# A four-block attention chain on one core: first block with keys masked by head instead of weights, and its first two groups in an order written out by hand

## The chip, the cores and the metric

The kernel runs on one core of one Trainium2 chip. The metric is the time of one execution on the device in microseconds. A profile of one execution shows what its engines did: TensorE (PE, with its weight loads as PEld), VectorE (DVE), ScalarE (ACT), GpSimd (POOL), and the queue of SyncE (SP) that issues the transfers.

## The reference, cut to what matters

x is 8 sequences of 256 tokens, 128 wide; ctx is 8 sequences of 64 tokens, 64 wide. Four blocks follow one another: a cross attention with 16 heads, a gate and a read mask; a cross attention with one head; a decoder of six layers (self attention with 16 heads of 64, cross attention, feed forward); a last cross attention. The change is in the first block and in what stands beside it:

```python
logits = jnp.einsum('bld,od->blo', hidden_states, ent_w)[..., 0] + ent_b[0]
aw = jax.nn.softmax(logits, axis=-1)
entropy = -jnp.sum(aw * jnp.log(aw + 1e-09), axis=-1)
read_mask = entropy > ENTROPY_THRESHOLD
q = jnp.einsum('bld,ed->ble', hidden_states, Wq)   # 16 heads of 8
k = jnp.einsum('bmd,ed->bme', memory_keys, Wk) + pos
v = jnp.einsum('bmd,ed->bme', memory_vectors, Wv)
attn = jax.nn.softmax(jnp.einsum('bhld,bhmd->bhlm', q, k) * scale, axis=-1)
memory_output = jnp.einsum('ble,oe->blo', attn_out, Wo)
h1 = jax.nn.silu(jnp.einsum('blf,gf->blg', gate_in, gate_w1) + gate_b1)
gate = jax.nn.sigmoid(jnp.einsum('blg,og->blo', h1, gate_w2) + gate_b2)
enhanced = _layernorm(hidden_states + gate * memory_output, ln_scale, ln_bias)
return jnp.where(read_mask[:, None, None], enhanced, hidden_states)
```

## The kernel before, in words

The 2048 tokens are 4 groups (g) of 4 tiles (i) of 128 tokens. schedule() writes one list of steps, and each engine walks that list and issues its part of each step in that order, with semaphores between them. So the order of the list is the order of every engine's queue: an instruction that waits holds all that stand behind it on its engine. Layers are numbered from -1 (the first block) to 5.

The list has a head and a main phase. The main phase is a loop over 384 units (a unit is one sequence and one pair of heads of the self attention of one layer), two at a time. Its first step is the scores ("sc", 0, 0), line 860. Between its steps chains of smaller steps are strewn in, one step a tick: the cross attention, the feed forward and the layer norms of the groups before. Of the first block the groups 2 and 3 run as such chains in the main phase. The head holds all that has to be done before the first unit: transfers, entropy and read mask (ent, eg), gate (og), splitting of weights (sw, wv), the padding masks of all 8 pairs of tiles (sm_a on GpSimd, line 1572, and sm_b on VectorE, lines 1284 and 1286), and the groups 0 and 1 of the first block.

The scores of the first block are one matmul of 128 tokens by 512 columns (8 heads by 64 keys), with both operands split into a high and a low part (lines 619 to 621). Before, the left operand is x itself (tn_hi, tn_lo). The right operand C holds the query weights of one head times the keys: wm masks the weights by head (lines 1273 and 1557), and cm multiplies them by the keys kT0, 16 matmuls of 128x128 for half a group (line 706). ScalarE casts the result to C_hi (line 1046), and VectorE subtracts to C_lo (line 1279).

For each tile VectorE takes the maximum (line 1313) and subtracts it (1317) from two banks, ScalarE takes the exponential (1075), VectorE sums (1323) and inverts (1325), GpSimd multiplies (1582), TensorE transposes (ct, 755), ScalarE copies (1080), TensorE multiplies by the values (co, 765; these, Vp, come from vt, line 732, copied by 1293 and 1070), and VectorE adds the gated result to x (1335). In the groups 0 and 1 two buffers for the scores take turns (cwork and pt). After four tiles come a layer norm (h_a to h_d; line 1397 writes t), the second block (q1_a to q1_h), and the layer norm ahead of the self attention (ln_a to ln_d), which ends with the low part of the new tokens (line 1616). From that and the split weights the queries and keys of the first pair of heads are made (qk, qe, ql), and "sc" begins.

## Time and profile before

| | |
|---|---|
| median of 3 runs | 2725.8 us (2720.23 to 2726.27) |
| the profiled execution's own time | 2723.24 us |
| its span, first to last instruction | 2720.9 us |
| busy: PE, DVE, ACT, POOL | 94%, 81%, 71%, 55% |
| mean granted TensorE clock | 0.972 |

The profile is one execution. Busy times overlap, since the engines run side by side. A clock of 1.00 is the full granted clock, 0.50 is half of it. An engine's share of busy time is a mean over stages that have different limits, so the head and the main phase are read apart.

### The profile page before, as it was taken

What the parts mean: (1) busy time and instruction counts of PE and PEld (TensorE: products, weight loads), DVE (VectorE), ACT (ScalarE), POOL (GpSimd) and SP (SyncE); (2) the same over time, 40 slices, a digit from 0 to 9 for tenths busy, and PEclk for the clock granted to TensorE, in tenths of its full rate; (3) what the DMA queues carried; (4) which work ended last, traced back from release to release, by engine and by line L of the source; (5) the groups of instructions that cost most, each with busy time, mean ns of one, the idle gap of its engine ahead of it and who ended that gap; (6) DMA issues with size and microseconds to landing.
All of it is one profiled execution on the core that took longest, in us unless ns stands there. A gap on an engine that the chain in (4) does not pass through costs nothing.

```text
span 2720.9 us, 55638 instructions
## 1 busy us (share of the span) xinstructions
PE 2546.9 (94%) x20402; PEld 2052.3 (75%) x20402; DVE 2206.4 (81%) x6495; ACT 1928.3 (71%) x5180; POOL 1493.3 (55%) x1576
## 2 busy tenths in 40 slices
PE   5678989999999999999999999999999999999975
PEld 3557767877877877887787787787787787787754
DVE  3767888888888888888888888888888888888873
ACT  3346767777777777777777777877877777776752
POOL 4334555565565665555665565665556565564442
PEclk7789999999999999999999999999999999999987
DMA  3000000000000000000000000000000000000000
GB/s 105 16 1 17 9 14 13 1 29 14 1 27 1 2 28 14 2 26 1 1 33 10 2 26 2 1 33 10 2 26 1 10 25 17 10 2 5 1 5 8
DMA packets 20463, 37.36 MB, mean 14 GB/s; under 512 B 2208, under 2 KB 9248, under 8 KB 20064
## 3 DMA queue, kind: packets, MB, share of 16 engines
q1 hardware_dynamic: 20192, 33.79, 3.9%
q8 instruction: 164, 2.69, 0.4%
q14 instruction: 107, 0.88, 0.1%
HBM read 32.74 MB, written 1.05 MB: 12 GB/s over the span
## 4 chain that ended last, share of the span: by engine, by line
PE 61%; DVE 29%; POOL 5%; ACT 2%; issue 2%; DMA 0%; SPq 0%; POOLq 0%; DVEq 0%
PE ps L891 8%; PE ps L860 8%; PE ps L872 8%; DVE work L1454 8%; DVE lnbuf L1371 6%; PE ps L765 5%; PE ps L619 5%; PE ps L621 4%; PE ps L620 4%; PE ps L905 4%; PE ps L755 4%; PE ps L938 3%; PE ps L929 3%; DVE qk_lo L1433 2%; DVE C_lo L1279 2%; POOL work L1641 2%
## 5 line engine op out<-in xcount | busy, mean ns | idle before, releaser
L1641 POOL TENSOR_TENSOR work<-work,rden 128x512 f32<-128x512 f32 x768 | 783.3, 1042 | 318.9 <-DVE rden L1460 318.7
L1145 ACT ACTIVATE work<-work,nmx 128x256 f32<-128x256 f32 x1536 | 761.8, 500 | 141.5 <-DVE nmx L1454 141.0
L1454 DVE CUSTOM_DVE_ANT_0 work<-ps,maskb,rowscale 128x256 f32<-128x256 f32 x1536 | 634.9, 479 | 59.3 <-PE ps L860 58.4
L1577 POOL TENSOR_TENSOR cwork<-cwork,cmx 128x1024 f32<-128x1024 f32 x94 | 179.0, 1904 | 426.1 <-DVE cmx L1311 426.1
L872 PE MATMUL ps<-ident,work 128*128 128x128 f32 x3072 | 404.9, 276 | 1.1 <-POOL work L1641 1.0
L872 PEld LDWEIGHTS ps<-ident,work 128*128 128x128 f32 x3072 | 344.0, 141 | 78.1 <-issue 63.4
L891 PE MATMUL ps<-pt,V 128*64 128x256 f32 x3072 | 374.5, 386 | 2.5 <-DVE Vp L1293 1.6
L1582 POOL TENSOR_TENSOR cwork<-cwork,crec 128x1024 f32<-128x1024 f32 x106 | 202.0, 1906 | 220.2 <-DVE crec L1325 220.2
L1131 ACT CAST qk_hi<-ps 128x512 fp32r<-128x512 f32 x384 | 220.0, 590 | 143.9 <-PE ps L621 131.5
L1464 DVE COPY pt<-ps 128x512 f32<-128x512 f32 x384 | 257.6, 676 | 76.0 <-PE ps L872 69.9
L1145 ACT ACTIVATION_READ_ACCUMULATOR work<-work,nmx 128x1 f32 x1536 | 291.1, 190 | 0.0
L891 PEld LDWEIGHTS ps<-pt,V 128*64 128x64 f32 x3072 | 203.9, 137 | 111.8 <-DVE Vp L1293 1.8
L1433 DVE TENSOR_TENSOR qk_lo<-ps,qk_hi 128x512 fp32r<-128x512 f32 x384 | 249.6, 678 | 22.7 <-ACT qk_hi L1131 22.4
L1151 ACT COPY pt<-ps 128x512 f32<-128x512 f32 x384 | 223.6, 582 | 49.9 <-PE ps L872 49.3
L860 PE MATMUL ps<-qk_hi 64*128 64x256 f32 x1536 | 245.4, 311 | 7.6 <-DVE qk_lo L1433 4.3
L765 PEld LDWEIGHTS ps<-Vp,cpt 128*128 128x128 f32 x1792 | 221.4, 196 | 13.8 <-issue 3.8
L765 PE MATMUL ps<-Vp,cpt 128*128 128x128 f32 x1792 | 224.4, 279 | 2.2 <-ACT cpt L1080 2.1
L860 PE MATMUL ps<-qk_lo,qk_hi 64*128 64x256 f32 x1536 | 222.0, 279 | 0.0
L860 PE MATMUL ps<-qk_hi,qk_lo 64*128 64x256 f32 x1536 | 221.3, 278 | 0.0
L905 PE MATMUL ps<-wo,oT 128*128 128x128 f32 x1536 | 205.4, 277 | 2.3 <-ACT oT L1155 2.3
L1371 DVE TENSOR_SCALAR lnbuf<-t,mv 128x128 f32<-128x128 f32 x288 | 181.4, 691 | 28.3 <-POOL mv L1595 28.3
L860 PEld LDWEIGHTS ps<-qk_hi 64*128 64x128 f32 x1536 | 150.5, 186 | 69.7 <-issue 54.7
(212 smaller groups left out, 5208.4 us busy)
## 6 DMA issues: line engine op xcount, KB each, us to landing
wo<-in_wo SPq DMA_DIRECT2D x12, 256.0 KB, 2.7
stage<-in_cqT SPq DMA_DIRECT2D x6, 512.0 KB, 3.3
stage<-in_co SPq DMA_DIRECT2D x6, 512.0 KB, 3.4
w<-in_w SPq DMA_DIRECT2D x12, 256.0 KB, 2.9
stage<-in_wv SPq DMA_DIRECT2D x5, 512.0 KB, 5.2
stage<-in_wq SPq DMA_DIRECT2D x10, 256.0 KB, 3.7
stage<-in_wk SPq DMA_DIRECT2D x10, 256.0 KB, 3.4
wo<-in_mask SPq DMA_DIRECT2D x8, 256.0 KB, 2.7
```

The lines of the kernel that those rows point to most:

```text
L765: m = pe.matmul(ps[:, 0:DM], cpt[:, 128 * hp:128 * hp + 128], Vp[:, i // 2, hp, :], start=hp == 0, stop=hp == NHP - 1)
L860: m = pe.matmul(pair[h][:, 256 * a:256 * a + 256], ql[p, hp % 2, 0, q], kl[p, hp % 2, 1, k], start=i == 0, stop=i == 2)
L872: m = pe.transpose(ps[:, 256 * kt + 128 * a:256 * kt + 128 * a + 128], P4[:, a, h, 128 * kt:128 * kt + 128], ident[:, :])
L891: m = pe.matmul(ps[64 * h:64 * h + 64, SEQ * b:SEQ * b + SEQ], V[:, 2 * b + kt, e], T[:, 512 * h + 256 * kt:512 * h + 256 * kt + 256], sta ...
L905: m = pe.matmul(ps[:, c], oT[:, c], wo[:, hp, :], start=hp == 0 and a == 0, stop=hp == NHP - 1 and a == GT - 1)
L1145: e = act.activation(P4[:, a, h, :], P4[:, a, h, :], ACT.Exp, bias=nmx[:, x, c:c + 1], scale=-1.0, accum_out=den[:, x, c:c + 1])
L1151: act.copy(T_of(l, u)[:, 0:512], banks.at("tu", l, u, 0)[:, :]).then_inc(up("act_tu", l, u), 1)
L1371: k = dve.tensor_scalar(lnbuf[:, j, 128 * c:128 * c + 128], t[:, GT * g + c, :], mv[:, x, c, 0:1], mv[:, x, c, 1:2], ALU.subtract, ALU.mult)
L1433: dve.tensor_tensor(qk_lo[:, hp % 2, i, :], ps[:, :], f(qk_hi[:, hp % 2, i, :]), ALU.subtract).then_inc(up("dve_qk", l, g, hp, i), 1)
L1454: k = dve.tensor_tensor_reduce(P4[:, a, h, :], ps[:, 256 * a:256 * a + 256], maskb[:, n, :], rowscale[:, n:n + 1], BIG, ALU.add, ALU.min, ...
L1464: dve.tensor_copy(T_of(l, u)[:, 512:1024], banks.at("tu", l, u, 1)[:, :]).then_inc(up("dve_tu", l, u), 1)
L1641: pool.tensor_tensor(P4[:, a, :, :], P4[:, a, :, :], r, ALU.mult).then_inc(up("pool_nm", l, u, a), 1)
```

## The change

What it does, part by part:

- C_hi and C_lo of a group are now the keys themselves, split once (kh), each multiplied by a mask of its head: two instructions on VectorE (C_hi) and two on GpSimd (C_lo), of 128x1024 each (ck). cm and its casts are gone from the four groups of the first block. The left operand is the query Wq x (q0): one matmul of 128x512 a group, cast by ScalarE and subtracted by VectorE.
- The masking of the output weights (wm) is one instruction on VectorE and one on GpSimd, of 128x1024 each.
- The order of the head is a string of letters, each of which takes the next step of one chain. In the groups 0 and 1 three buffers take turns (cwork, pt, work). The results of group 0 wait in one bank and are gated together (cg).
- The gate works on two groups at a time, in both halves of the partitions.
- Of the 8 padding masks 2 are made in the head and 6 in the main phase. A unit waits for the mask of its own sequence alone. The second pair of heads (qk 1) and the first values (v) come behind the first scores.
- Transfers are issued in another order, x in four pieces; the raw masks land in G and the output weights are loaded in the head. The bias of the second block is added ahead of its result (q1_b) and not behind it.

```diff
-            yield from folded(l, g)
+            yield [("ck", g)]
+            yield []
...
     def self_mask():
-        for i in range(NT // 2):
+        for i in range(2, NT // 2):
             yield [("sm_a", i)]
             yield [("sm_b", i)]
+            yield []
...
-    add("kv")
-    for g in range(NG):
-        add("tn_x", g)
...
-    back.start(cross(-1, 0, 2))
-    back.start(self_mask())
-    tick(14)
-    back.start(cross(-1, 1, 2))
...
+    def first_tiles(g, *j):
+
+        def ended(i):
+            yield [("ct", -1, g, i)]
+            yield [("co", -1, g, i, *j)]
+
+        for i in range(GT):
+            yield [("cs", -1, g, i)]
+            yield [("ce", -1, g, i)]
+            if i:
+                yield [("cn", -1, g, i - 1)]
+            if i > 1:
+                yield from ended(i - 2)
+        yield [("cn", -1, g, GT - 1)]
+        yield from ended(GT - 2)
+        yield from ended(GT - 1)
+
...
+    head = dict(
+        k=pieces(("begin",), ("k0",), ("wm",), ("kh",), ("ck", 0)),
+        x=pieces(*[("q0", g) for g in range(NG)]),
+        h=pieces(("h0", 0), ("h0", 1), ("vt", -1, 0, 0), ("vt", -1, 0, 1)),
+        w=pieces(("kv",), ("vw",)),
+        e=pieces(("ent",), ("eg_a",), ("eg_b",), ("eg_c",), ("eg_d",)),
+        o=gate_chain(),
+        t=first_tiles(0),
+        g=joined(pieces(("cg", 0, j0)), (piece for piece in first_and_second(0, j0) if piece)),
+        u=joined(pieces(("ck", 1), ("vt", -1, 1, 0), ("vt", -1, 1, 1)), first_tiles(1, j1, before1), first_and_second(1, j1)),
+        s=pieces(("sw", 0, 0), ("sw", 0, 1), ("wv", 0, 0), ("wv", 0, 1)),
+        m=pieces(("sm_a", 0), ("sm_b", 0), ("sm_a", 1), ("sm_b", 1)))
+    for letter in "kkkkkwxxhhhthttxtttetottetttttxeoeottotoommstteootuwomgssmguuguguugusuugguuguguguguugguggguguuguu":
+        plan.extend(next(head[letter]))
+    for letter in "kxhweotgsm":
+        assert next(head[letter], None) is None, letter
...
+    back.start(head["u"])
...
+            qk(1, "qk", "qe", "ql")
+            for n in range(GT):
+                v(0, 0, n)
             back.start(cross(-1, 2, 4))
+            back.start(self_mask())
         tick()
...
+            if (l, g) in ((-1, 0), (-1, 1)):
+                return (cwork[:, :], pt[:, 1, :], work[:, 3, :])[(GT * g + i) % 3]
...
+        def masked(par):
+
+            dst = WMo[:, 1024 * par:1024 * par + 1024].rearrange("p (h d) -> p h d", h=NHP)
+            return (dst, small("wo0T").unsqueeze(1).to_broadcast([128, NHP, DM]),
+                    hmask[:, par:H0:2].unsqueeze(2).to_broadcast([128, NHP, DM]))
+
+        def head_keys(C, k, g, par):
+
+            return (C[:, :, 1:3, :] if par else C[:, :, 0:4:3, :],
+                    f(k)[:, 128 * g:128 * g + 128].rearrange("p (b k) -> p b k", b=2).unsqueeze(1).to_broadcast([128, NHP, 2, NCTX]),
+                    hmask[:, par:H0:2].unsqueeze(2).unsqueeze(3).to_broadcast([128, NHP, 2, NCTX]))
+
+        def co_bank(l, g, i):
+
+            return banks.at("co", l, g)[:, DM * i:DM * i + DM] if (l, g) == (-1, 0) else banks.at("co", l, g, i)[:, 0:DM]
 
...
+            def q0(g):
+                ps, before = banks.take("q0", g, free=("dve_tx", g))
+                on.wait_ge(*at(*before))
+                on.wait_ge(*at("ld_xT" + str(g)))
+                pe.matmul(ps[:, :], small("wq0T"), xT[:, tok(g)], start=True, stop=True).then_inc(up("pe_q0", g), 1)
...
+            def og_x(p):
+                ps, before = banks.take("gx", p, free=("dve_sl", p, 1), hold=True)
+                on.wait_ge(*at(*before))
+                for i in range(2):
+                    on.wait_ge(*at("ld_xT" + str(2 * p + i)))
+                    m = pe.matmul(ps[64 * i:64 * i + 64, :], small("g1x"), xT[:, tok(2 * p + i)], start=True, stop=True)
+                m.then_inc(up("pe_gx", p), 1)
...
+            def kh():
+                on.wait_ge(*at("dve_k0"))
+                act.copy(k_hi, kT0).then_inc(up("act_kh"), 1)
...
+            def q0(g):
+                on.wait_ge(*at("pe_q0", g))
+                act.copy(tn_hi[:, tok(g)], banks.at("q0", g)[:, :]).then_inc(up("act_tx", g), 1)
...
+            def ck(g):
+                on.wait_ge(*at("act_kh"))
+                if g:
+                    on.wait_ge(*at("pe_cs", -1, g - 1, GT - 1, 1))
+                for par in range(2):
+                    dst, k, h = head_keys(C_hi, k_hi, g, par)
+                    dve.tensor_tensor(dst, k, h, ALU.mult).then_inc(up("dve_ck", g, par), 1)
...
+            def cg(g, j):
+                on.wait_ge(*at("pe_co", -1, g, GT - 1))
+                for i in range(GT):
+                    gated(g, i, j)
...
-                on.wait_ge(*at("dve_sm", NT // 2 - 1, 1))
-                on.wait_ge(*at("pool_tx", NG - 1))
+                on.wait_ge(*at("dve_sm", 2 * g + b, 1))
+                on.wait_ge(*at("dve_tx", NG - 1))
...
+            def ck(g):
+                on.wait_ge(*at("dve_kh"))
+                if g:
+                    on.wait_ge(*at("pe_cs", -1, g - 1, GT - 1, 1))
+                for par in range(2):
+                    dst, k, h = head_keys(C_lo, k_lo, g, par)
+                    pool.tensor_tensor(dst, k, h, ALU.mult).then_inc(up("pool_ck", g, par), 1)
...
+                sp.dma_start(ctxT[0:64, :], A["ctxT"]).then_inc(up("ld_in", by=16), 16)
+                sp.dma_start(hmask[:, :], A["hmask"]).then_inc(up("ld_in", by=16), 16)
                 sp.dma_start(hTf[:, 0:n_small], A["small"]).then_inc(up("ld_in", by=16), 16)
-                sp.dma_start(ctxT[0:64, :], A["ctxT"]).then_inc(up("ld_in", by=16), 16)
-                sp.dma_start(ctxT[64:128, :], A["ctxT"]).then_inc(up("ld_in", by=16), 16)
-                sp.dma_start(hmask[:, :], A["hmask"]).then_inc(up("ld_in", by=16), 16)
+                for g in range(NG):
+                    sp.dma_start(xT[:, tok(g)], A["xT"][:, tok(g)]).then_inc(up("ld_xT" + str(g), by=16), 16)
```

On TensorE, at the start of the program, the rows ahead of the first scores read so before (ident is the identity, H the folded values, hT the small weights, stage the masked query weights, C the keys by head):

```order
L668 MATMUL ps<-work,hT 64x512
L718 MATMUL ps<-Vp,hT 64x512 x4
L676 MATMUL ps<-hT,work 128x1 x4
L668 MATMUL ps<-work,hT 64x512
L676 MATMUL ps<-hT,work 128x1 x4
L706 MATMUL ps<-hT,stage 128x128 x16
L732 MATMUL ps<-H,ctx_u 128x512 x4
L619 MATMUL ps<-C_hi,tn_hi 128x512
```

And this is all that now stands ahead of the same scores on TensorE:

```order
L665 MATMUL ps<-pt,hT 128x512
L677 MATMUL ps<-pt,hT 128x512 x2
L671 MATMUL ps<-work,hT 128x512 x2
L765 MATMUL ps<-Vp,hT 64x512 x4
L779 MATMUL ps<-H,ctx_u 128x512 x2
L657 MATMUL ps<-C_hi,tn_hi 128x512
```

Entropy, gate and the folding are gone from in front of the scores, and two query matmuls (L671) have come there.

On VectorE, among the tiles of group 0, these rows stood behind the second tile's subtraction before (csum is a tile's sum, rowscale the padding mask's):

```order
L1323 TENSOR_REDUCE csum<-cwork 128x16
L1325 RECIPROCAL crec<-csum 128x16
L1284 TENSOR_REDUCE rowscale<-maskb 128x2
L1286 TENSOR_SCALAR rowscale<-rowscale 128x2
L1313 TENSOR_REDUCE cmx<-ps 128x8
```

Now there stand, behind the third tile's subtraction, the entropy and the gate's start:

```order
L1271 COPY V<-hT 128x1 x8
L1312 TENSOR_REDUCE V<-pt 64x8
L1314 TENSOR_SCALAR V<-V 64x8
L1319 TENSOR_SCALAR V<-ps,cols 64x4 x2
L1408 TENSOR_REDUCE csum<-pt 128x16
L1410 RECIPROCAL crec<-csum 128x16
L1278 TENSOR_SCALAR V<-ps,cols 8x256
```

The masks have left this place, and what ran ahead of the tiles now runs between them.

On GpSimd, where the head ends, the rows were (tn_lo ends the head, rden normalizes a unit):

```order
L1616 TENSOR_TENSOR tn_lo<-lnbuf,tn_hi 128x512
L1641 TENSOR_TENSOR work<-work,rden 128x512 x8
L1634 TENSOR_TENSOR t<-t,rows 128x512
L1641 TENSOR_TENSOR work<-work,rden 128x512 x2
L1582 TENSOR_TENSOR cwork<-cwork,crec 128x1024
```

and are now:

```order
L1715 TENSOR_TENSOR tn_lo<-lnbuf,tn_hi 128x512
L1656 TENSOR_TENSOR C_lo<-stage,hmask 128x8x2x64
L1656 TENSOR_TENSOR C_lo<-stage,hmask 128x8x128
L1671 TENSOR_SCALAR maskb<-G 128x512
L1740 TENSOR_TENSOR work<-work,rden 128x512 x2
```

The keys of group 2 and a padding mask stand ahead of the first unit's normalization.

## Rows read from the trace of the kernel before

**Rows 1.** The page's part 1: busy time and share of the span.

```profile
PE 2546.9 (94%) x20402; PEld 2052.3 (75%) x20402; DVE 2206.4 (81%) x6495; ACT 1928.3 (71%) x5180; POOL 1493.3 (55%) x1576
```

**Rows 2.** Stretches: width, PE, PEld, DVE, ACT, POOL busy; clock, DMA share, GB/s.

```profile
66.10:115.40 49.30, 27.07 (x160) 23.21 (x160) 38.20 (x68) 14.56 (x23) 19.22 (x16) 0.78 0.09 27
115.40:159.70 44.30, 25.61 (x139) 21.34 (x139) 25.37 (x57) 12.34 (x21) 16.49 (x20) 0.73 0.00 1
...
166.90:350.00 183.10, 167.59 (x1346) 136.46 (x1346) 146.47 (x439) 122.23 (x335) 80.98 (x91) 0.95 0.03 10
350.00:1000.00 650.00, 627.76 (x5133) 507.65 (x5133) 548.50 (x1633) 492.49 (x1342) 383.33 (x399) 0.99 0.04 12
```

**Rows 3.** The timeline's milestones: start, length, engine, line, operation, idle before.

```profile
6.48 2.07 PE L627 MATMUL ps<-pt,hT 64*128 64x512 f32 x2 [6.48 <-DMA ctx_u<-in_ctx_pairs]
...
66.18 0.69 DVE L1313 TENSOR_REDUCE cmx<-ps 128x8 f32<-128x512 f32 x1
...
114.83 0.49 DVE L1397 SCALAR_TENSOR_TENSOR t<-t,rinv,lnbuf 128x256 f32<-128x256 f32 x1
...
158.33 1.30 POOL L1616 TENSOR_TENSOR tn_lo<-lnbuf,tn_hi 128x512 fp32r<-128x512 f32 x1
...
166.87 0.38 PE L860 MATMUL ps<-qk_hi 64*128 64x256 f32 x2
```

**Rows 4.** Transfers of the first 60 us: issues, size, us to landing.

```profile
hT<-in_small SPq DMA_DIRECT2D x1, 513.0 KB, 3.6
```

**Rows 5.** The timeline of TensorE in the first 20 us.

```profile
8.35 3.62 PE L631 MATMUL ps<-pt,hT 64*128 64x512 f32 x4
```

**Rows 6.** TensorE's groups of the first 60 us: count, busy, mean ns.

```profile
L718 PE MATMUL ps<-Vp,hT 128*64 128x512 f32 x8 | 5.0, 1022 | 0.0
```

**Rows 7.** VectorE's groups from 66.1 to 115.4 us: count, busy, mean ns.

```profile
L1313 DVE TENSOR_REDUCE cmx<-ps 128x8 f32<-128x512 f32 x11 | 7.5, 685 | 5.0 <-PE ps L621 4.9
L1286 DVE TENSOR_SCALAR rowscale<-rowscale 128x2 f32<-128x2 f32 x5 | 5.9, 1177 | 0.2
L1317 DVE TENSOR_TENSOR cwork<-ps,cmx 128x512 f32<-128x512 f32 x6 | 4.2, 692 | 0.2
L1293 DVE COPY Vp<-ps 64x512 f32<-64x512 f32 x5 | 3.5, 690 | 0.8 <-PE ps L732 0.7
L1284 DVE TENSOR_REDUCE rowscale<-maskb 128x2 f32<-128x512 bf16 x5 | 3.2, 638 | 0.0
...
L1279 DVE TENSOR_TENSOR C_lo<-ps,C_hi 128x512 fp32r<-128x512 f32 x4 | 2.6, 680 | 1.8 <-ACT C_hi L1046 1.8
```

**Rows 8.** The stretch of entropy, gate and weight masking, columns as in rows 2.

```profile
18.90:48.00 29.10, 17.35 (x56) 9.58 (x56) 13.42 (x48) 7.08 (x16) 7.93 (x11) 0.63 0.09 26
```

**Rows 9.** VectorE's groups of that stretch: weight masking and the gate.

```profile
L1256 DVE SCALAR_TENSOR_TENSOR work<-ps,V,work 64x256 f32<-64x256 f32 x8 | 3.5, 471 | 11.5 <-ACT work L1035 11.5
L1273 DVE TENSOR_SCALAR Vp<-hT,hmask 128x128 f32<-128x128 f32 x12 | 2.5, 271 | 0.0
L1273 DVE TENSOR_SCALAR stage<-hT,hmask 128x128 f32<-128x128 f32 x12 | 2.5, 278 | 0.0
```

**Rows 10.** GpSimd's groups of the first 300 us: the padding masks.

```profile
L1572 POOL TENSOR_SCALAR maskb<-wo 128x512 bf16<-128x512 int32 x8 | 15.4, 1923 | 1.7 <-DMA wo<-in_mask 1.7
```

**Rows 11.** The timeline: two links of the second block on TensorE.

```profile
115.46 1.08 PE L782 MATMUL ps<-ident,t 128*128 128x128 f32 x4 [6.94 <-DVE t L1397]
...
117.31 2.05 PE L790 MATMUL ps<-hT,wq 128*128 128x512 f32 x2 [0.77 <-ACT hT L1113]
```

**Rows 12.** The timeline: GpSimd and VectorE at one time, and VectorE alone.

```profile
137.24 1.90 POOL L1582 TENSOR_TENSOR cwork<-cwork,crec 128x1024 f32<-128x1024 f32 x1 [6.41 <-DVE crec L1325]
```

```profile
137.69 1.80 DVE L1420 TENSOR_TENSOR hT<-hT,crec 128x128 f32<-128x128 f32 x2
...
186.68 0.49 DVE L1420 TENSOR_TENSOR hT<-hT,crec 128x128 f32<-128x128 f32 x2
```

**Rows 13.** The timeline: the first of four half foldings in the main phase.

```profile
168.99 1.95 PE L706 MATMUL ps<-hT,stage 128*128 128x128 f32 x16
...
175.67 2.89 PE L706 MATMUL ps<-hT,stage 128*128 128x128 f32 x16
```

More of the change, by code:

```diff
@@ L342, in schedule, with pieces @@
-    back.start(self_mask())
-    tick(14)
-    back.start(cross(-1, 1, 2))
-    while ("ln_d", 0, 0, 0) not in {step[:4] for step in plan}:
-        tick()
+    def pieces(*chain):
+        return iter([[piece] for piece in chain])
+    def first_tiles(g, *j):
[12 more added lines that the diff above has]
+        yield from ended(GT - 1)
@@ new lines, in joined, with gate_chain @@
+    def joined(*chains):
+        for chain in chains:
+            yield from chain
+    def gate_chain():
+        yield [("og_a",)]
+        for p in range(2):
+            yield [("og_x", p)]
+        for p in range(2):
+            yield [("og_s", p)]
+            yield [("og_r", p)]
+        yield [("og_g",)]
+        yield [("og_m",)]
+    j0, before0 = ln.take("dve_hd", 0, 3)
+    j1, before1 = ln.take("dve_hd", 1, 3)
+    head = dict(
[10 more added lines that the diff above has]
+        m=pieces(("sm_a", 0), ("sm_b", 0), ("sm_a", 1), ("sm_b", 1)))
```

288 lines of the change are left out of this document (137 added, 151 removed).

## The prediction

> **What bounds the kernel now.** I read the busy times first: TensorE is busy for 94% of the span [rows 1]. But that is a mean of two regimes, which the table of stretches shows [rows 2]. From 350 to 1000 us TensorE is busy 627.8 of 650 us at clock 0.99, so there it is the bound. In the head it is not: from 66.1 to 115.4 us it is busy 27.1 of 49.3 us and VectorE 38.2; from 115.4 to 159.7 us they are busy 25.6 and 25.4 of 44.3 us, so nothing is full there and a chain of waits sets the time. The timeline gives the milestones [rows 3]: the inputs are there at 6.5 us; VectorE takes the first maximum of a score at 66.2; the first tokens of group 0 are written until 115.3 (114.83 and 0.49); the low part of the tokens for the first layer is ready at 159.6; the first unit's scores start at 166.9. The main phase follows this start with its own 384 units, so each microsecond off the 166.9 comes off the whole, unless the main phase has to take over work. I therefore work out the four stretches of the new head and then what the main phase gains and loses.
>
> **Stretch A, to the first maximum (66.2 us now).** What is removed from the front: the entropy and gate work, over half of which is waiting (VectorE is busy 13.4 of 29.1 us from 18.9 to 48.0 [rows 8]), the weight splits, and the folding. What stays ahead of the scores: the wait for small weights, which took 3.6 us from the issue [rows 4]; it is now third in the queue, issued at about 1.9 us (estimate from the two issues ahead of it), so it lands at 5.5. Then TensorE has one key matmul, two for the second block, two query matmuls and four half ones for the values. Two matmuls of 512 columns took 3.62 us in the first 12 us, with pieces 0.86 us apart [rows 5]: some 1.7 us each, five make 8.5. The four for the values took 5.0 us [rows 6]. That ends at 19.0; half of the values' matmuls (1.0) and the first half of the scores (0.7) give 20.7. The other inputs are ready by then: on VectorE keys 0.7, weight mask 1.3, low part 0.7 and two key masks 2.6 end near 13; GpSimd's two key masks, at 1.9 each like its row of 1024 elements [rows 12], near 14, or near 17 if they take turns (below). **A: 20.7.**
>
> **Stretch B, to group 0's tokens (49.1 us now).** VectorE is the fullest, so its work is listed. Now 38.2 us [rows 2]. Out go five mask steps, 5.9 + 3.2, and four C_lo, 2.6 [rows 7]. In come: one more maximum (0.7), two more subtractions (1.4) and three more value copies (2.1), because two tiles of group 1 and all copies now fall in here [rows 7]; the entropy and gate work, 13.4 of stretch 18.9 to 48.0 less the 24 weight masks (5.0) and half of the gate's eight products (1.6, since four now do both halves) [rows 8, 9], with 1.7 for the copies and the second mask's products outside that stretch: 8.5; two key masks at 1.25 (bounds: 0.69, the row of half the size, and 1.9, GpSimd's for the same size): 2.5; two low parts of queries, 1.4; two mask steps of 0.64 and 0.8 to 1.2: 2.9 to 3.6. Sum 38.2 - 9.1 - 2.6 + 4.2 + 8.5 + 2.5 + 1.4 + 2.9 = 46.0. Idle time was 49.3 - 38.2 = 11.1 us. The third buffer takes the wait of a tile for its buffer away, but the gate now waits for the entropy matmuls behind it in TensorE's queue; I take 8 us, from bounds 0 and 11. **B: 54**, which is no shorter than now: this stretch is filled, not cut. It ends at 74.7.
>
> **Stretch C, to the tokens' low part (44.3 us now).** VectorE has 25.4 us. Group 1's layer norm and read mask and two of its tiles' scores leave (8.3 by the same rows): 17.1. The chain through the second block and the layer norm, without waiting, has some twenty links between 0.4 and 2 us: transposes 1.08 and the query 2.05 at a low clock [rows 11], the end 1.30 [rows 3]; I add them to 18.4. So C lies between 18.4 (all else hidden) and 35.5 (nothing hidden). The tiles of group 1 stand between the links in every queue; I take 28. It ends at 102.7.
>
> **Stretch D, to the first scores (7.2 us now).** Only one pair of heads stands ahead, not two and four values. From the row of the low part to the second subtraction took 4.3 us. The first scores start at **107.0**, so the head gives 166.9 - 107.0 = 59.9 us.
>
> **The main phase.** Gone behind the old start: four half foldings of the groups 2 and 3, 1.95 and 2.89 us the first two, the later two 1.95 each: 8.7 us of TensorE [rows 13]. In a stretch where TensorE is busy 167.6 of 183.1 us [rows 2] that counts nearly in full. Added: transposes and products of group 1's last tiles, some 3 us of TensorE. Six padding masks: 1.92 us each on GpSimd, 11.5 [rows 10], hidden by its idle time (81 of 183 us busy) except where one stands ahead of a unit's normalization; and 0.64 + 1.18 us each on VectorE [rows 7], 10.9, where VectorE is busy 146.5 of 183.1. Of these I take 4 us on the path (bounds 0 and 10.9). The key masks of two groups replace eight C_lo subtractions of 0.68 (5.4 us) by four of 1.25 (5.0) on VectorE, an even trade; GpSimd's 7.6 us are hidden, again unless a unit's normalization is behind them.
>
> The two engines also get in each other's way. A small product of VectorE took 0.25 us each alone (0.49 for two) and 1.80 for two when it met GpSimd's multiplication, and ended with it [rows 12]. The pairs of key masks are issued on both engines at once. I take 3 us for these waits in the main phase; the bounds are 0 and four waits of a GpSimd instruction, 7.6. The Trainium skill, "SBUF — State Buffer", on the separate sides of SBUF, states that a VectorE instruction with two SBUF inputs and a GpSimd instruction that reads SBUF exclude one another for a whole instruction; by that rule the upper bound is the right one, and the row agrees with it.
>
> Main phase: -8.7 + 3 + 4 + 3 = +1.3. Sum against the profiled execution: 2723.2 - 59.9 + 1.3 = 2664.6 us. The median of the runs lies 2.6 above that execution, so the forecast on the scale of the median is **2667 us**.
>
> **The rivals.**
> - *The queues fit better than I allow.* B's idle time is 2, C is 22, and the masks hide in the main phase: 2667 - 6 - 6 - 6 = 2649. For it: three buffers, and VectorE with 17.1 us of work in C. Against it: the low clock of the head, 0.73 and 0.78 [rows 2], which stretches every TensorE link. Chance 0.15.
> - *The new order blocks.* One instruction that waits holds its engine: entropy behind tiles, sums behind the second block. C stays at 35.5 or more and B's idle time at 11, with the masks fully on the path: 2667 + 7.5 + 3 + 7 = 2684, up to 2700 if stretch C keeps its 44.3. For it: TensorE idled 18.7 us in C now, and the links are the same. Chance 0.14.
> - *The key masks take turns.* Each VectorE mask waits for a GpSimd one, in the head too (four waits of 1.9, against none in my sum) and in the main phase (7.6 against 3), and the next units wait with it: 2667 + 7.6 + 4.6 = 2679. Chance 0.10. The rule named above is what would make it so.
> - *Slower than before.* The masking instructions read two broadcast operands over four dimensions, which no row shows. Five of GpSimd's (one weight mask, two for each of two groups) lie in the head. If such an instruction took over 13.9 us and not 1.9 (59.9 / 5 = 12 more), the gain would be gone, and the two groups of the main phase would add 48. The nearest row, with one broadcast operand, is 1.90. Chance 0.02.
> - *No change*, since the main phase would start late for another cause, such as the output weights or the padding masks not being there: they are loaded in the head with tens of microseconds to spare. Chance 0.01.
> - My forecast, 2656 to 2678: 0.58.
>
> **How the numbers follow.** The forecast's own range comes from B (46 to 57) and C (23 to 33) and not from the sum of all bounds. For 8 in 10 I reach into the first rival and the second: 2650 to 2687. A measurement of this kernel tells 0.3% (8 us) from no change. Faster by more than that holds in all cases but the last two: 0.97; within it 0.01; slower 0.02.
>
> **What would show each step.** A: the first maximum at 19 to 23 us. B: the last write of group 0's tokens (now by L1493) at 70 to 79 us, VectorE over 80% busy in between. C: the low part (L1715) at 97 to 108 us. D: the first unit's scores at 101 to 113 us. Main phase: no matmul of 128x128 from the keys, and about the same time from the first scores to the end as the 2554.0 us now (2720.9 - 166.9), within 9 us. GpSimd's key mask at 1.9 to 2.5 us each. I would be wrong if VectorE sat idle in B for over 15 us, if C stayed near 40, or if the main phase grew by over 10 us.

## The result, and the profile after

The changed kernel takes **2674.2 us** (median of 4 runs, 2672.9 to 2675.4), the kernel before 2724.8 (4 runs, 2720.2 to 2726.3). The ratio is 0.9819, with a 95% interval of 0.9807 to 0.9831: faster by 1.8%. The forecast was 2667 with a range of 2650 to 2687: the measured time lies 7 us above it, inside the range. The profiled execution of the changed kernel took 2673.8 us, its span is 2671.8.

The page's first part, to be read beside [rows 1] (busy time, share of the span, instructions):

```profile
PE 2522.2 (94%) x20284; PEld 2027.1 (76%) x20284; DVE 2200.9 (82%) x6466; ACT 1918.6 (72%) x5162; POOL 1503.3 (56%) x1573
```

TensorE's share is again 94%; the shares don't tell where 49 us of span went. The timeline's milestones do, beside [rows 3] (start, length, engine, line, operation):

```profile
19.23 0.69 DVE L1398 TENSOR_REDUCE cmx<-ps 128x8 f32<-128x512 f32 x1
...
80.90 0.48 DVE L1493 SCALAR_TENSOR_TENSOR t<-t,rinv,lnbuf 128x256 f32<-128x256 f32 x1
...
107.46 1.27 POOL L1715 TENSOR_TENSOR tn_lo<-lnbuf,tn_hi 128x512 fp32r<-128x512 f32 x1
...
111.84 0.39 PE L920 MATMUL ps<-qk_hi 64*128 64x256 f32 x2 [1.40 <-DVE qk_lo L1530]
```

First maximum at 19.2 us (66.2 before), group 0's tokens written until 81.4 (115.3), the tokens' low part at 108.7 (159.6), the first unit's scores at 111.8 (166.9). The head gave 55.0 us, and the rest of the span takes 2671.8 - 111.8 = 2560.0 us where it took 2554.0.

The table of stretches, beside [rows 2] (width, then busy time of PE, PEld, DVE, ACT, POOL, then granted clock, DMA share, GB/s). Its rows are stretch A, stretch B, stretch C, the first units, and the stretch in which TensorE is the bound:

```profile
0.00:19.20 19.20, 13.63 (x28) 4.90 (x28) 9.07 (x9) 6.78 (x10) 7.95 (x10) 1.00 0.86 260
19.20:81.40 62.20, 39.88 (x219) 27.43 (x218) 48.32 (x99) 24.75 (x42) 27.77 (x23) 0.85 0.10 35
81.40:108.70 27.30, 21.26 (x116) 17.10 (x116) 16.42 (x38) 9.74 (x17) 13.43 (x14) 0.78 0.00 1
111.80:295.00 183.20, 160.94 (x1268) 129.48 (x1268) 153.56 (x445) 117.67 (x322) 99.74 (x103) 0.96 0.05 15
295.00:945.00 650.00, 626.96 (x5122) 507.64 (x5119) 544.60 (x1631) 487.84 (x1335) 378.50 (x399) 0.99 0.04 12
```

From 295 us on TensorE is as busy as before (627.0 of 650 us against 627.8). In the first units VectorE is busier than before (153.6 against 146.5 of some 183 us), GpSimd too (99.7 against 81.0), and TensorE does less (160.9 against 167.6).

Against the forecast: A 19.2 (20.7 forecast), B 62.2 (54), C 27.3 (28), D 3.1 (4.3), and the main phase 6.0 longer (1.3). So B and the main phase hold the whole miss. For B, the list of waits shows what VectorE waited for (waiting line, releaser, us in total, times, longest):

```profile
DVE V L1319 <- PE ps L712: 5.2, 1, 5.2
DVE rmask L1305 <- PE ps L705: 3.0, 1, 3.0
DVE work L1327 <- ACT work L1100: 2.5, 1, 2.5
DVE tn_lo L1345 <- ACT tn_hi L1083: 1.2, 1, 1.2
```

The longest is the gate's: L1319 adds the gate's bias to a small matmul, L712. What TensorE did ahead of L712 is in its timeline (in brackets: idle before, and what ended it):

```profile
31.25 5.63 PE L694 MATMUL ps<-work,V 128*8 128x256 f32 x16 [7.02 <-DVE work L1402]
36.81 0.28 PE L712 MATMUL ps<-V,hT 64*64 64x8 f32 x4
```

and in VectorE's at the same place:

```profile
29.97 0.69 DVE L1402 TENSOR_TENSOR work<-ps,cmx 128x512 f32<-128x512 f32 x1
30.58 0.57 DVE L1271 COPY V<-hT 128x1 f32<-128x1 f32 x8
...
37.14 0.47 DVE L1319 TENSOR_SCALAR V<-ps,cols 64x4 f32<-64x4 f32 x2 [5.21 <-PE ps L712]
```

The entropy's matmuls (L694) need eight copied columns (L1271, 0.57 us). These stand in VectorE's queue behind the third tile's subtractions. TensorE sits idle for 7.0 us up to 31.25, then takes 5.6 us for the entropy, and VectorE, which has meanwhile got to the gate, waits 5.2 us for the matmul behind it. The releaser printed at L694 is L1402, the instruction ahead of the copies; the copies are what it waits for. That was a theory at this point; E9 tests it.

### The profile page after: what moved, and what is told of

It reads as the page before. It is cut to its first block, busy times and chain, and to the rows that moved or that the text cites. A ratio compares the mean times of both kernels' runs of the same rounds, so it can differ in the third digit from the quotient of the medians.

```text
span 2671.8 us, 55351 instructions
## 1 busy us (share of the span) xinstructions
PE 2522.2 (94%) x20284; PEld 2027.1 (76%) x20284; DVE 2200.9 (82%) x6466; ACT 1918.6 (72%) x5162; POOL 1503.3 (56%) x1573
## 4 chain that ended last, share of the span: by engine, by line
PE 61%; DVE 29%; POOL 5%; ACT 3%; issue 2%; DMA 0%; SPq 0%; POOLq 0%
PE ps L951 8%; PE ps L920 8%; DVE work L1551 8%; PE ps L932 8%; DVE lnbuf L1467 6%; PE ps L821 5%; PE ps L657 5%; PE ps L659 5%; PE ps L658 4%; PE ps L965 4%; PE ps L806 3%; PE ps L998 3%; PE ps L989 3%; DVE qk_lo L1530 2%; DVE C_lo L1364 2%; POOL work L1740 2%
## 5 line engine op out<-in xcount | busy, mean ns | idle before, releaser
L821 PEld LDWEIGHTS ps<-Vp,cpt 128*128 128x128 f32 x1792 | 221.3, 196 | 13.3 <-issue 3.6
L821 PE MATMUL ps<-Vp,cpt 128*128 128x128 f32 x1792 | 224.9, 280 | 2.9 <-ACT cpt L1148 2.7
```

Of the source, the lines that this page charges most:

```text
L821: m = pe.matmul(ps, cpt[:, 128 * hp:128 * hp + 128], Vp[:, i // 2, hp, :], start=hp == 0, stop=hp == NHP - 1)
```

## The experiments

All variants are edits of the changed kernel and were timed against the kernel before on the same chip; that kernel's median was 2724.2 to 2725.3 us in each comparison. "First scores" and "rest" (from there to the span's end) are from each one's profile.

| kernel | median us | ratio to before, 95% interval | first scores at us | rest us |
|---|---|---|---|---|
| before | 2724.8 | | 166.9 | 2554.0 |
| changed | 2674.2 | 0.9819 (0.9807 to 0.9831) | 111.8 | 2560.0 |
| E1 old order | 2720.6 | 0.9989 (0.9981 to 0.9998) | 167.7 | 2549.9 |
| E2 masks in head | 2685.7 | 0.9860 (0.9845 to 0.9875) | 127.4 | 2554.5 |
| E3 two buffers | 2700.8 | 0.9915 (0.9901 to 0.9928) | 139.1 | 2559.9 |
| E4 keys on VectorE | 2677.2 | 0.9827 (0.9814 to 0.9841) | 111.8 | 2562.9 |
| E5 entropy first | 2688.0 | 0.9867 (0.9853 to 0.9881) | 122.7 | 2562.2 |
| E6 group 1 first | 2698.8 | 0.9905 (0.9889 to 0.9921) | 134.3 | 2563.1 |
| E7 gate late | 2673.8 | 0.9818 (0.9805 to 0.9831) | 111.8 | 2559.9 |
| E8 masks late | 2676.0 | 0.9823 (0.9810 to 0.9836) | 112.0 | 2563.3 |
| E9 early copy | 2668.0 | 0.9797 (0.9783 to 0.9810) | 106.5 | 2559.4 |
| E10 pairs ahead | 2673.2 | 0.9812 (0.9799 to 0.9825) | 114.6 | 2557.3 |
| E11 second block filled | 2672.5 | 0.9810 (0.9796 to 0.9823) | 111.2 | 2559.8 |
| E12 E9, E10, E11 together | 2669.1 | 0.9797 (0.9784 to 0.9810) | 110.1 | 2557.0 |

### E1: the new operations in the old order

```diff
-    for letter in "kkkkkwxxhhhthttxtttetottet...":
-        plan.extend(next(head[letter]))
...
+    add("begin")
+    add("k0")
+    add("kh")
+    add("kv")
+    add("vw")
+    for g in range(NG):
+        add("q0", g)
+    add("ent")
+    back.start(pieces(("eg_a",), ("eg_b",), ("eg_c",), ("eg_d",)))
+    back.start(gate_chain())
...
+    back.start(cross(-1, 0, 2))
+    back.start(self_mask())
+    tick(14)
+    back.start(cross(-1, 1, 2))
```

> The operations of the changed kernel (unfolded keys masked by head, one mask instruction for eight, the gate of two groups at a time, three buffers) written in the order of the kernel before: entropy and gate first, all padding masks in the head, two pairs of queries and the values ahead of the first unit. If the gain comes mainly from the new order, which puts tiles into the waits of the entropy and gate part, the time is 2700 to 2725 us, that is 25 us or more above the changed kernel's 2674, and the first scores start at 135 us or later. If the cheaper operations alone give most of it (rival: the order matters little, because every engine was waiting anyway), it is 2670 to 2690, with first scores below 125. I lean to the first, at about 2705.

Measured: 2720.6 us, 4 us under the kernel before. The milestones of its timeline (the same operations as above, with this kernel's line numbers):

```profile
62.39 0.69 DVE L1406 TENSOR_REDUCE cmx<-ps 128x8 f32<-128x512 f32 x1
...
113.17 0.48 DVE L1501 SCALAR_TENSOR_TENSOR t<-t,rinv,lnbuf 128x256 f32<-128x256 f32 x1
...
158.79 1.26 POOL L1723 TENSOR_TENSOR tn_lo<-lnbuf,tn_hi 128x512 fp32r<-128x512 f32 x1 [0.20 <-ACT tn_hi L1185]
...
167.73 0.38 PE L928 MATMUL ps<-qk_hi 64*128 64x256 f32 x2
```

The key masks in place of the folding, the one mask instruction for eight, the gate by twos and even the third buffer give 66.2 - 62.4 = 3.8 us up to the first maximum, and nothing by the first scores; the 4 us of the whole lie behind them, in a rest of 2549.9 us for 2554.0. Of the 50.6 us, 46.4 go away with the order. So the cheaper operations and the third buffer, in the old order, are worth 4 us. That these operations are needed too, for the new order to start its tiles this early, is an argument: no run has the new order with the old operations. The first theory held, nearer to the upper end of its 2700 to 2725 than to the 2705 I leaned to.

### E5 and E6: which part of the order

E5 sets all steps of the entropy and the gate (e, o) ahead of the first tile, and the last two query matmuls (x) ahead of them; E6 sets all of group 1's tile steps of the head (u) ahead of the second block of group 0 (g):

```diff
-    "kkkkkwxxhhhthttxtttetottetttttxeoeottotoommstteootuwomgssmguuguguugusuugg..."
+E5  "kkkkkwxxhhhhxxeeeeeoooooooootttttttttttttttttmmstttuwmgssmguug..."
+E6  "...stteootuwomssmuuuuuusuu...ugg...g"
```

> The changed kernel with one thing undone in its order: the entropy and the gate stand ahead of the first tile, as in the kernel before; group 1's tiles still stand between the steps of group 0's second block, and three buffers stay. With the whole old order the time went back to 2720.6, so this says which part of the order pays. If it is that the entropy and gate work, mostly waits when alone, is spread between tiles, the first maximum comes at 50 to 60 us, stretch B shrinks by the 10 to 14 us of that work, the first scores start at 132 to 142 us, and the time is 2694 to 2705. If the pay lies in group 1's tiles beside the second block, stretch C stays at 27 us and the whole is below 2690.

> The changed kernel, but all tile steps of group 1 that the head has stand ahead of group 0's second block and not between its steps. If the interleaving is what cut stretch C from 44.3 to 27.4 us, the two pieces of work now lie one after the other: group 0's chain alone took at least 18.4 us by the rows, and group 1's tiles' VectorE work of 8.3 us and their waits come ahead of it. The first scores then start 12 to 22 us later, and the time is 2685 to 2697. If the queues fit as well in that order, it stays within 5 us of 2674.

Measured: E5 2688.0 us, 13.8 more than the changed kernel, first scores 10.8 later. That is less than the 2694 to 2705 of its theory and on the rival's side of 2690; C stayed at 26.3 us, as the rival said, and yet B shrank, as the theory said. Both places pay. The first maximum came at 43.8 us, 24.6 later, and B shrank to 49.4 (until 93.25): of the 24.6 us that the entropy and gate take in front, 12.8 come back in B. E6 2698.8 us, 24.6 more, first scores 22.5 later, just over its theory's 2685 to 2697. E6 also shows the second block's chain with nothing beside it, from the last token (108.1 us) to the low part (129.9):

```profile
108.10:129.90 21.80, 9.45 (x30) 6.23 (x30) 5.00 (x19) 4.17 (x8) 4.78 (x9) 0.50 0.00 1
```

The chain alone takes 21.8 us, in which no engine is busy for even half the time, at granted clock 0.50, the lower of TensorE's two levels (1.2 GHz). With group 1's tiles beside it, it takes 27.3, at 0.78 (stretch C above), and 21.3 us of TensorE's and 16.4 of VectorE's work are done in it. The tiles cost 5.5 us beside the chain. Ahead of it they stretch the part from the first maximum to the last token from 62.2 to 87.8 us. Of the two pieces of the order, this is the larger. The two together are 13.8 + 24.6 = 38.4 us of the 46.4 that E1 gives back; no run says where the other 8 lie, or whether the pieces add up.

### E3: two buffers in place of three

```diff
-                return (cwork[:, :], pt[:, 1, :], work[:, 3, :])[(GT * g + i) % 3]
+                return (cwork[:, :], pt[:, 1, :])[(GT * g + i) % 2]
...
         for i in range(GT):
+            if i > 1:
+                yield from ended(i - 2)
             yield [("cs", -1, g, i)]
...
-            if i > 1:
-                yield from ended(i - 2)
```

> The changed kernel with two buffers of probabilities for groups 0 and 1 in place of three; a tile's scores now stand behind the end of the tile two before it, and nothing else changes. If the third buffer carries part of the gain, stretch B (first maximum to the last write of group 0's tokens, 62.2 us) grows by 3 to 10 us and the whole to 2678 to 2686. If VectorE's own work bounds that stretch (48.3 of 62.2 us busy), it changes by less than 3 us, 2672 to 2677. I lean to the first, at 2680.

Measured: 2700.8 us, 26.6 more, well over the 2678 to 2686 of its theory. B grew from 62.2 to 75.9 us (19.17 to 95.05) and C from 27.3 to 40.9. VectorE's wait at L1319 grew from 5.2 to 9.4 us, and its longest new wait is for the scores of the fourth tile:

```profile
53.57 0.69 DVE L1398 TENSOR_REDUCE cmx<-ps 128x8 f32<-128x512 f32 x1 [7.93 <-PE ps L659]
```

Without the third buffer a tile's scores wait for the end of the tile two before it, and since this stands in TensorE's queue, everything behind it waits too. This order and the third buffer belong together: E1 has three buffers and the old order and gains nothing, E3 has the new order and two buffers and loses half of the gain. E3 also moves a tile's scores behind the end of an earlier tile, since two buffers demand it; how much of the 26.6 us this shift alone costs, with three buffers, no run shows.

### E2, E8 and E10: what the main phase lost

E2 makes all eight padding masks in the head. E8 leaves GpSimd's part of the six in place and moves VectorE's part (L1369, L1371) to units 10 to 44. E10 sets the second pair of queries and the four value products ahead of the first unit again:

```diff
+E2:     m=pieces(*[(x, i) for i in range(NT // 2) for x in ("sm_a", "sm_b")]))
+E2  "...stteootuwomgssmguugugmmuugusummugguugmmugugugmmuuggugmmgguguummguu"
...
+E8:         for i, at_k in ((2, 10), (3, 12), (4, 28), (5, 30), (6, 42), (7, 44)):
+                if k == at_k:
+                    add("sm_b", i)
...
+E10:    for pair in range(2):
+            qk(pair, "qk", "qe", "ql")
+        for n in range(GT):
+            v(0, 0, n)
```

> The changed kernel with all eight padding masks made in the head, none in the main phase (six steps move ahead of the first unit). The theory that the masks cost the main phase its 5.9 us more than before says: main phase shorter by 4 to 8 us, the head longer by 3 to 8 us, sum within 5 us of 2674, and the offset of the unit starts against the kernel before, which grew by 15 us between units 14 and 30 and fell back to 8, is mostly gone. The rival says that the offset has another cause (the chain of group 3 running beside the units): then the main phase stays at 2560 us within 2, and the whole is 2677 to 2684, since the head only gets longer.

> The changed kernel with VectorE's part of the six padding masks in the main phase (0.67 and 0.17 us each) not in its first units but one or two units ahead of the group that needs it; GpSimd's part stays. With all masks in the head the main phase was 2554.5 us against 2560.0. If it is VectorE's 5.0 us that TensorE waits for where VectorE is nearly full, the late places (two at unit 10 to 12, the others at 28 to 44) give back 0 to 3 us: 2671 to 2674. If it is GpSimd's 1.95 us ahead of the units' normalization, nothing changes: 2674 within 1 us.

> The changed kernel, but the second pair of queries and the four value products stand ahead of the first unit, as in the kernel before. Stretch D (4.4 us from the low part of the tokens to the first scores) goes back towards 7.2 us, and the main phase no longer has that work between its first units. With the whole old order the main phase was 10.1 us shorter than in the changed kernel, of which the masks explain 5.5; if these pairs are the other part, the main phase shortens by 3 to 5 us and the head grows by 2 to 4 us, and the time is 2672 to 2676. If they cost nothing in the main phase, it is 2676 to 2678.

Measured: with the masks in the head the rest is 5.5 us shorter, 2554.5, as it was before the change. But the head is 15.6 us longer, more than the 3 to 8 expected, so the whole is 11.5 us slower. The groups of the masks in the changed kernel's first units (111.8 to 295 us) are

```profile
L1671 POOL TENSOR_SCALAR maskb<-G 128x512 bf16<-128x512 int32 x6 | 11.7, 1952 | 0.0
L1369 DVE TENSOR_REDUCE rowscale<-maskb 128x2 f32<-128x512 bf16 x6 | 4.0, 670 | 0.8 <-POOL maskb L1671 0.8
```

(count, busy us, mean ns): 1.95 us each on GpSimd and 0.67 on VectorE, where L1371 adds 0.17 each. Six of them cost 5.5 us in the main phase and 15.6 in the head, where they stand between the links of a chain. The offset of the unit starts against the kernel before also went down, though not away: at unit 28 from 17.5 us to 9.9, at unit 48 from 8.0 to 2.1. The bulge around unit 28 is there without the masks too, so it has another cause; by unit 40 it has shrunk in both, to 8.0 and 0.5.

E8 told less: 2676.0 us, 1.8 more, with a rest of 2563.3. The unit starts came 1.7 us earlier up to unit 10, and then fell behind by 1.9 at unit 16 and 3.8 at unit 48. Neither theory had that, and the 1.8 us are no more than the spread of this kernel's runs (2673.9 to 2678.3). The unit starts show that VectorE's part costs something where it stands; what of the 5.5 us is GpSimd's stays open.

E10: the rest is 2.6 us shorter, the head 2.7 longer, 2673.2 in all, which can't be told from the changed kernel. So these steps cost the same at either place.

### E4: do the two engines' key masks get in each other's way?

```diff
+                on.wait_ge(*at("dve_kh"))
+                for par in range(2):
+                    dst, k, h = head_keys(C_lo, k_lo, g, par)
+                    dve.tensor_tensor(dst, k, h, ALU.mult).then_inc(up("pool_ck", g, par), 1)
```

(on VectorE, behind the masks of the high part; GpSimd's are gone)

> The changed kernel with the low part's key masks too on VectorE: eight instructions of 128x1024 move from GpSimd to VectorE, so that the two engines no longer mask keys side by side. Each cost 1.9 us on GpSimd alone; on VectorE 1.25 us by my estimate. If the turn-taking of the two engines costs what the addition of VectorE's busy time does (it was stretched by some 4 us in the head), the time stays within 3 us of 2674. If only VectorE's work counts, it rises by four masks in the head (5 us) and four in the main phase partly hidden: 2677 to 2684. If the turn-taking was the larger cost, it falls to 2666 to 2671.

Measured: 2677.2 us, where the first two theories meet, with first scores at 111.8 as in the changed kernel and a rest 2.9 longer. The timelines say why the head didn't move. In the changed kernel the first two pairs of masks run at one time on VectorE and GpSimd; later, at 119.93, VectorE's pair runs without GpSimd's:

```profile
10.09 4.06 DVE L1358 TENSOR_TENSOR C_hi<-stage,hmask 128x1024 fp32r<-128x1024 f32 x2
...
119.93 2.35 DVE L1358 TENSOR_TENSOR C_hi<-stage,hmask 128x1024 fp32r<-128x1024 f32 x2
```

```profile
10.26 5.66 POOL L1656 TENSOR_TENSOR C_lo<-stage,hmask 128x1024 fp32r<-128x1024 f32 x2 [2.76 <-DVE stage L1341]
```

and in E4 both pairs run on VectorE:

```profile
9.96 2.35 DVE L1358 TENSOR_TENSOR C_hi<-stage,hmask 128x1024 fp32r<-128x1024 f32 x2
12.23 2.35 DVE L1362 TENSOR_TENSOR C_lo<-stage,hmask 128x1024 fp32r<-128x1024 f32 x2
```

GpSimd's pair alone took 3.76 to 3.78 us later on. Side by side the two engines took 4.06 and 5.66 us for 2.35 and 3.78 us of work: the pairs ended at 14.15 and 15.92, and 10.09 + 2.35 + 3.78 would be 16.2. They all but took turns. Four masks on VectorE alone ended at 14.58. So the help of GpSimd is worth 0.4 us on VectorE here, and its price up to the first scores is nothing: ahead of the first tile VectorE waits 1.68 us in the changed kernel, and 1.61 in E4, for TensorE's value products (L779). The expected rise of 5 us for VectorE's own work in the head was wrong for the same reason.

### E7, E9, E11 and E12: the idle time of stretch B

E7 moves the gate's first step back by three tile steps (two, says its expectation) and the entropy's second step, behind the 16 matmuls, by one. E9 puts the copies and the pooling first in VectorE's queue. E11 moves two gate steps and the two padding masks between the steps of the second block:

```diff
-E7  "...tttetottetttttx..."
+E7  "...tttettttoettttx..."
...
  E9              c.then_inc(up("dve_entw"), 1)
+                 dve.tensor_reduce(pooled, ctxT[0:64, :]...).then_inc(up("dve_og", 0), 1)
...
-E9          do = dict(ent=ent, eg_a=eg_a, eg_b=eg_b,
+E9          do = dict(begin=ent, eg_a=eg_a, eg_b=eg_b,
...
+E11 "...xeoeottotoostteotuwgssoguumgugouugmusumuggmuuguguguguguugg..."
```

> The changed kernel with the first gate step two tile steps later, so that the first matmuls of the gate stand further behind the entropy's 16 matmuls. VectorE waited 5.2 us for a tile's matmul and 3.0 us for the gate's small one in stretch B. If the place of these steps in TensorE's queue causes its 13.9 us of idle time, stretch B shortens by 1 to 5 us and the time is 2669 to 2673. If the wait only moves to the next instruction in VectorE's queue, it is within 1.5 us of 2674.

> The changed kernel; only VectorE's eight one-column copies for the entropy (0.57 us) and the two instructions that pool the context (0.67 and 0.16 us) stand first in VectorE's queue, where it idles to 7.75 us, and no longer behind the third tile's subtractions. In the trace of the changed kernel TensorE sits idle for 7.0 us up to 31.25 us for that copy, then runs the 16 entropy matmuls in 5.6 us at the low clock, and VectorE then waits 5.2 us for the matmul behind them. If that chain is the cause of stretch B's excess (62.2 us against the forecast of 54), TensorE does the entropy in its idle time, the wait of 5.2 us goes, B shortens by 4 to 7 us, and the time is 2667 to 2671. If VectorE's wait only moves to a later instruction, as it did when the gate was put later, B shortens by the moved 1.4 us at most, and the time is 2672 to 2674.

> The changed kernel with two of the gate's steps and the two padding masks that lie in stretch B moved between the steps of the second block, stretch C, where VectorE is busy 16.4 of 27.4 us. If B is bound by VectorE's work and C by its chain, B shortens by 3 to 6 us and C grows by less than 2: 2669 to 2673. If every added step between the links delays the chain by its own length, nothing is gained: 2673 to 2678.

Measured, E7: 2673.8 us, no change. VectorE reached L1319 later and waited 5.9 us there, for the same matmul:

```profile
40.42 0.47 DVE L1319 TENSOR_SCALAR V<-ps,cols 64x4 f32<-64x4 f32 x2 [5.86 <-PE ps L712]
```

The waiting instruction had been moved, and the pooling that its matmul needs had moved with it.

E9: **2668.0 us**, 6.2 less than the changed kernel, the fastest of all together with E12. First VectorE's start, then TensorE's entropy and the gate's add, in its timeline:

```profile
5.62 0.58 DVE L1271 COPY V<-hT 128x1 f32<-128x1 f32 x8 [5.62 <-DMA hT<-in_small]
...
31.06 0.46 DVE L1319 TENSOR_SCALAR V<-ps,cols 64x4 f32<-64x4 f32 x2
```

```profile
24.65 3.62 PE L694 MATMUL ps<-work,V 128*8 128x256 f32 x16
28.20 0.28 PE L712 MATMUL ps<-V,hT 64*64 64x8 f32 x4
```

TensorE's 7.0 us of idle time ahead of the entropy and VectorE's wait of 5.2 are gone, and the 16 matmuls themselves took 3.62 us in place of 5.63. A new wait came up behind them, for the scores of the fourth tile:

```profile
37.24 0.69 DVE L1398 TENSOR_REDUCE cmx<-ps 128x8 f32<-128x512 f32 x1 [2.05 <-PE ps L659]
```

The rows of the two stretches of the entropy's matmuls, of the changed kernel and of E9, show the granted clock (the third number from the end: 0.63 and 1.00):

```profile
31.20:36.90 5.70, 5.65 (x20) 1.91 (x20) 0.69 (x2) 0.55 (x1) 0.00 (x0) 0.63 0.00 0
```

```profile
24.60:28.30 3.70, 3.70 (x21) 1.46 (x20) 3.63 (x6) 1.06 (x1) 0.00 (x0) 1.00 0.00 1
```

In the changed kernel TensorE had done nothing for 7.0 us, in E9 it came straight from other matmuls. B is 56.8 us in E9 (19.71 to 76.54) and VectorE idle for 10.2 of them, against 62.2 and 13.9. Its first scores come 5.3 us earlier, so its theory held. The edit moves two things, the copies (0.57 us) that TensorE's entropy waits for, and the pooling (0.67 and 0.16 us) that the gate's L712 needs next. The waits of the changed kernel point to the copies, since there the pooling was done at 31.93, long before TensorE came to L712 at 36.81. But 1.7 us of the gain are VectorE's work, which fell from 48.3 to 46.6 in B, and what the copies alone would give was not run.

E11: 2672.5 us, 1.6 less, with a spread of runs (2671.9 to 2673.6) that overlaps the changed kernel's. B and C in it:

```profile
18.86:80.85 61.99, 39.40 (x219) 27.50 (x218) 45.14 (x94) 24.70 (x42) 24.47 (x21) 0.82 0.10 37
80.85:108.08 27.23, 21.11 (x116) 16.96 (x116) 18.84 (x43) 10.01 (x18) 15.53 (x15) 0.78 0.04 11
```

B lost 3.2 us of VectorE's work (45.1 for 48.3) and stayed at 62.0 us, where 3 to 6 less were expected: its idle time took up what the work gave, 16.9 us for 13.9, with the wait at L1319 still at 5.0. C took 2.4 us more work in the same 27.2 us. So here B's length was set by its waits and not by how much VectorE had to do, and C had room.

> Three edits together on the changed kernel: the early copies and pooling (alone 2668.0, that is 6.2 us less), two gate steps and two padding masks between the steps of the second block (alone 2672.5, 1.6 less), and the second pair of queries with the four value products ahead of the first unit (alone 2673.2, 0.9 less). If the three act on different waits, they add up: 8.7 us less, 2665.5, within 2 us. If the gate steps' gain was a part of the same wait for the entropy matmuls that the early copy already removes, it is 2667 to 2669.

Measured, E12: 2669.1 us, not faster than E9 alone. They don't add up. Its rest is 2.3 us shorter than E9's, but the first scores start 3.5 later, of which 2.7 is E10's trade; the 0.8 left is less than these runs can place. The version to keep is E9.

## Why the prediction was right, and where it was off

- **Sign and size.** Forecast 2667, measured 2674.2. The errors of the five terms (A, B, C, D, main phase) are -1.5, +8.2, -0.7, -1.2 and +4.7 us, in sum 9.5 on the span: the three small ones took back 3.4 of 12.9. On the scale of the medians 7.2 are left, because before's profiled execution lay 2.6 us under the median of its three runs on record then, and the changed kernel's only 0.4 under its own.
- **A, the first maximum: near, by terms that partly cancel.** 19.2 for 20.7. TensorE was busy without a gap from 5.57 us on, as the sum had it, and E4 confirms that the key masks have slack there. But the values' four matmuls (eight halves) took 2.0 us and not 5.0: the row of the 5.0 lay at a granted clock of 0.57 (36.5 to 40.6 us of the kernel before), and here it was 1.00. And the end was not the scores' first half, ready at 18.7, but VectorE, which had two copies of values ahead of the maximum until 19.2, a step that the sum didn't have:

```profile
14.69 2.01 PE L765 MATMUL ps<-Vp,hT 128*64 128x512 f32 x8
17.79 1.41 DVE L1378 COPY Vp<-ps 64x512 f32<-64x512 f32 x2 [1.68 <-PE ps L779]
```

- **B: the step that failed.** I took its idle time as 8 us "from bounds 0 and 11". It was 13.9, over my upper bound, which was the idle time of the same stretch before. That bound left out that the entropy brings its own waits with it when it comes in. I had named the place ("the gate now waits for the entropy matmuls behind it in TensorE's queue"), but not followed the entropy's matmuls back to what they need: a copy in VectorE's queue. E9 gives back 3.7 us of the idle time by moving that copy and the pooling. The other 2.2 us of the excess are in the waits that remain; no run takes them out. One of them is the 3.0 us for the entropy's small second matmul (L705), which stood behind a tile's matmuls that ran at a granted clock of 0.54 (51.9 to 58.7 us): its 16 of L821 took 3.78 us there and 2.05 later in B. VectorE's work was 48.3 for 46.0. Two instructions stretched beside GpSimd are 2.4 us of it, L1307 (1.73 us for 0.17, shown below) and L1282 (1.15 us for 0.34 in E7); the other terms were not measured one by one. The form of the term was wrong too: it adds an idle time to VectorE's work, and in E11 the work fell by 3.2 us and the idle time rose by 3.0.
- **C: right, in part by luck.** 27.3 for 28, but the 28 was a choice between bounds of 18.4 and 35.5, not a sum. E6 gives the cause and the price: the chain alone takes 21.8, 3.4 more than the links added up to, and the tiles beside it 5.5.
- **D: right in kind, 1.2 us too long.** 3.1 for 4.3.
- **Main phase: the sum lacked a term.** +6.0 for +1.3. I took the second pair of queries and the values out of D and did not put them in the main phase. E10 prices them at 2.6 us. The masks, of which I took 4 us, cost 5.5 by E2. With both, 1.3 + 2.6 + 1.5 = 5.4, against 6.0. The other terms have no run each. E1 has two of them together, the foldings gone and the engines' waits, without masks, second pair and group 1's tiles: its rest is 4.1 us shorter than before's, where the sum has 8.7 - 3 = 5.7.
- **The rivals.** "The key masks take turns" was right on the mechanism and wrong on the price: in the head E4 without them starts its scores at the same time, and in the main phase it is slower, not faster. Since E4 also gives VectorE more work there, it doesn't tell whether the waits of the main phase are 3 us or 7.6. "The new order blocks" came true at one place, the entropy's copy, at some 5 us and not 17. "The queues fit better" can be had in part: E9 is 2668. Nothing showed a masking instruction of unusual length: alone 1.18 us on VectorE, just under the 1.25 taken, and 1.9 on GpSimd.
- **A third buffer was worth more than I knew.** The prediction gives it half a sentence and no size; E3 makes it 26.6 us in this order, with the step that two buffers shift.
- **My signs of failure.** VectorE idle in B for over 15 us (13.9), C near 40 (27.3), main phase over 10 us longer (6.0): none came. First maximum, low part (it starts at 107.5) and first scores fell into their ranges. Three signs missed: the last write, at 80.9, was just past 70 to 79, VectorE's share in B was 78%, not over 80, and GpSimd's first two key masks took 2.8 us each, over the 1.9 to 2.5.

## What to carry to other kernels

When serial work is moved between other work, follow each of its instructions back to its inputs on every queue. The waiting matmul was seen here, but not the 0.57 us copy that fed it, which stood behind work it had nothing to do with. Putting it and the pooling first, 1.4 us of small instructions in all, gave 6.2 us. If an operand depends only on what is loaded first, prepare it first.

A chain at 21.8 us with engines under half busy (E6) is cheapest filled: the neighbour's tiles cost 5.5 us beside it. But that needs the buffers, or the first one without a free buffer stops the queue for all (E3).

Where steps are taken from one term of a sum, enter them in another in the same line.

## What the runs showed of the hardware that I had not expected

A small VectorE instruction can take ten times its time beside GpSimd. [rows 12] had shown this for a product with two inputs; here it met one with a single input of eight columns. From 57 us in the changed kernel, VectorE and GpSimd in the timeline:

```profile
59.30 0.17 DVE L1305 COPY rmask<-ps 128x8 f32<-128x8 f32 x1 [3.02 <-PE ps L705]
59.50 1.73 DVE L1307 TENSOR_SCALAR rinv<-rmask 128x8 f32<-128x8 f32 x1
61.14 2.76 DVE L1358 TENSOR_TENSOR C_hi<-stage,hmask 128x1024 fp32r<-128x1024 f32 x2
...
68.10 0.75 DVE L1371 TENSOR_SCALAR rowscale<-rowscale 128x2 f32<-128x2 f32 x1
```

```profile
57.42 3.78 POOL L1656 TENSOR_TENSOR C_lo<-stage,hmask 128x1024 fp32r<-128x1024 f32 x2
61.15 2.98 POOL L1671 TENSOR_SCALAR maskb<-G 128x512 bf16<-128x512 int32 x1
```

L1307 works on 128x8 elements like the copy ahead of it (0.17 us), takes 1.73, and ends at 61.23, when GpSimd's pair ends (61.20). E4, where GpSimd has no key masks and is idle at this place, has the same instruction at 0.17 us:

```profile
59.24 0.17 DVE L1307 TENSOR_SCALAR rinv<-rmask 128x8 f32<-128x8 f32 x1
```

In the changed kernel VectorE's masks run next, and GpSimd's mask of 1.95 us takes 2.98 beside them. Both engines lose, and the page counts the wait as busy time, so VectorE's share in B is overstated by it. The Trainium skill, "SBUF — State Buffer", section on the two separate sides of SBUF, states that VectorE and GpSimd lock a shared pair of ports for a whole instruction, if VectorE's has two SBUF inputs or runs in a two-port mode; the rows agree for both kinds, the key masks with two inputs and L1307 with one. That L1307 ran in such a mode is not in the trace.

The granted clock was 0.50 for the whole 21.8 us of E6's lone chain, and 0.63 over the entropy's matmuls after 7.0 us of idleness, against 1.00 for the same matmuls in E9. So an idle gap was paid twice: once as the gap, and once as 2.0 us (5.63 - 3.62) more for what came behind it.
